# Eight 128x1024 tiles turned by DMA in place of TensorE, with the normed tiles in four homes

### Which function is being tuned?

```python
def reference(x, Wq, Wk, Wv, Wo, bo, Wg, bg, decay_param, w_gate, w_up, w_down):   # x: (4, 4096, 1024)
    xn = _layernorm(x, axis=-1)
    # linear attention with decay, M = 64
    decay = 0.9 + sigmoid(decay_param) * (0.999 - 0.9)
    q, k, v = xn @ Wq, xn @ Wk, xn @ Wv
    g = sigmoid(xn @ Wg + bg)[..., 0]
    # per token: S = decay * S + (g k)(g v)^T ;  out = q @ S
    s = outs @ Wo + bo
    # feed-forward, hidden 3072, integer weights with scale 1/127
    h = silu(xn @ w_gate.T / 127) * (xn @ w_up.T / 127)
    f = h @ w_down.T / 127
    return x + s * silu(f)
```

### What was edited?

Tiles 8 to 15 are no longer turned by TensorE and copied by ScalarE. A new stage `turn` on ScalarE waits for the tile's norm and requests a transposing DMA from the normed tile to `xnT`, with one semaphore for each of four homes. The normed tiles of 8, 9, 12 and 13 lie in the two `xnt` buffers; those of 10, 11, 14 and 15 are written in place, over the first half of the bytes of their own `xs` buffer. So x tiles 14 and 15 can be requested only when the turned tiles 10 and 11 have landed; SyncE waits for that and requests them, and tiles 12 and 13 stay with ScalarE. Norms 12 and 13 wait for the landings of tiles 8 and 9. The first `T_half` sum waits for the landings of tiles 12 to 15.

```diff
--- before.py
+++ after.py
@@ -149,14 +149,14 @@
     at = (7, 8, 9, 11, 12, 13, 15, 16)
     normed = [k + 2 for k in at]
     normed[1:3] = 11, 12
-    norms = {normed[j]: [("norm", 8 + j)] for j in range(1, 8)}
+    norms = {normed[j]: [("norm", 8 + j), ("turn", 8 + j)] for j in range(1, 8)}
+    norms[normed[1]].insert(1, ("turn", 8))
     for j in range(8):
         hook(at[j]).append(("stats", 8 + j))
     hook(9).append(("norm", 8))
     for j in range(8):
         if j < 4:
-            hook(max(normed[j], 10)).append(("x_load", 12 + j))
-        hook(at[j] + (4 if j < 3 else 3)).extend([("tr", 8 + j), ("ev", 8 + j)])
+            hook((10, 11, 12, 13)[j]).append(("x_load", 12 + j))
         hook(18 + j).extend([("kvg", 8 + j), ("kvg_ev", 8 + j)])
     hook(19).extend([("gu_pre", 24), ("gu_pre", 25)])
     hook(24).extend([("gu_pre", 26), ("gu_pre", 27), ("gu_pre", 28)])
@@ -268,6 +268,7 @@
         ld_const = sem("ld_const")
         ld_wa = sem("ld_wa")
         ld_wo = sem("ld_wo")
+        ld_xnT = [sem(f"ld_xnT{i}") for i in range(4)]
         ld_x = [sem(f"ld_x{i}") for i in range(8)]
         ld_xp = [sem(f"ld_xp{i}") for i in range(2)]
         ld_gate = [sem(f"ld_gate{i}") for i in range(NGU)]
@@ -356,10 +357,18 @@
             return (ld_x[i], 16) if i < 8 else (ld_x[i % NXS], 16 * (i // NXS))
 
         def xnT_by_act(i):
-            return i in (1, 6) or i >= 8
+            return i in (1, 6)
+
+        def xnt_home(i):
+
+            if i >= 8 and i % 4 >= 2:
+                return xs[i % 4][:].bitcast(F16)[:, 0:D]
+            return xnt[i % 2]
 
         def xnT_done(i):
 
+            if i >= 8:
+                return ld_xnT[i % 4], 16 * (i // 4 - 1)
             if xnT_by_act(i):
                 return act_xnT, sum(xnT_by_act(j) for j in range(i + 1))
             return dve_xnT, sum(not xnT_by_act(j) for j in range(i + 1))
@@ -373,7 +382,7 @@
             return sem_of[stage], i + 1
 
         side_bank, side_free, at = {}, {}, [None, None]
-        for n, unit in enumerate(u for u in order if u[0] in SIDE and not (u[0] == "tr" and u[1] < 8)):
+        for n, unit in enumerate(u for u in order if u[0] in SIDE and u[0] != "tr"):
             side_bank[unit] = bank[6 + n % 2]
             if at[n % 2]:
                 side_free[unit] = read_out(*at[n % 2])
@@ -1059,7 +1068,8 @@
                 elif stage == "T_half":
                     if i == 0:
                         v.wait_ge(pe_m4, 2 * (NPAIR - 1))
-                        v.wait_ge(*xnT_done(15))
+                        for j in range(12, 16):
+                            v.wait_ge(*xnT_done(j))
                     T_sum(1, i)
 
                 elif stage == "S_half":
@@ -1167,18 +1177,25 @@
 
                 if stage == "norm":
                     s.wait_ge(pool_nb, i + 1)
-                    if i >= 2:
-                        s.wait_ge(pe_tr, i - 1)
-                    s.activation(out=xnt[i % 2], in_=x_tile(i), func=AF.Identity,
+                    if 2 <= i < 10:
+                        s.wait_ge(pe_tr, min(i - 1, 8))
+                    elif i in (12, 13):
+                        s.wait_ge(*xnT_done(i - 4))
+                    s.activation(out=xnt_home(i), in_=x_tile(i), func=AF.Identity,
                                  scale=rs[:, i:i + 1], bias=nb[:, i:i + 1]).then_inc(act_norm, 1)
 
                 elif stage == "ev" and xnT_by_act(i):
                     s.wait_ge(pe_tr, i + 1)
+                    s.activation(out=bass.AP(xnT, (i % 8) * 128, [[NDC * NH, 128], [NH, NDC], [1, 128]]),
+                                 in_=side_bank["tr", i].bitcast(F16)[:], func=AF.Copy).then_inc(act_xnT, 1)
+
+                elif stage == "turn":
+                    s.wait_ge(act_norm, i + 1)
                     if i == 8:
                         s.wait_ge(pe_dprod, dprod(1, 6))
                         s.wait_ge(ld_tc[0], 16)
-                    s.activation(out=bass.AP(xnT, (i % 8) * 128, [[NDC * NH, 128], [NH, NDC], [1, 128]]),
-                                 in_=side_bank["tr", i].bitcast(F16)[:], func=AF.Copy).then_inc(act_xnT, 1)
+                    s.dma_start_transpose(out=bass.AP(xnT, (i % 8) * 128, [[NDC * NH, 128], [NH, NDC], [1, 128]]),
+                                          in_=xnt_home(i)).then_inc(xnT_done(i)[0], 16)
 
                 elif stage == "qkT":
                     c = i % 8
@@ -1243,7 +1260,7 @@
                     s.activation(out=m5[i % 2][:], in_=D_D[:], func=AF.Copy).then_inc(act_dseed, 1)
                 elif stage == "dsilu":
                     dsilu(*i)
-                elif stage == "x_load" and i >= 12:
+                elif stage == "x_load" and i in (12, 13):
                     s.wait_ge(act_norm, i - NXS + 1)
                     s.dma_start(out=x_tile(i), in_=xtm[i * 128:(i + 1) * 128, :]).then_inc(x_landed(i)[0], 16)
                 elif stage == "tcopy_act":
@@ -1356,8 +1373,10 @@
         @block.sync
         def _(y):
             for stage, i in order:
-                if stage == "x_load" and i < 12:
-                    if i >= 8:
+                if stage == "x_load" and i not in (12, 13):
+                    if i >= 14:
+                        y.wait_ge(*xnT_done(i - 4))
+                    elif i >= 8:
                         y.wait_ge((pe_m5, pe_m6, pe_m7, pe_m4)[i - 8], 2 * (NPAIR - 1))
                     y.dma_start(out=x_tile(i), in_=xtm[i * 128:(i + 1) * 128, :]).then_inc(x_landed(i)[0], 16)
                 elif stage == "res_load":
```

### Where does the old version spend its time?

The page is one execution under the profiler, slowest core; times in us unless marked ns, Lnnn a source line. Parts: engine busy times, 40 slices in busy tenths (PEclk is TensorE's granted clock), DMA queues, the critical chain, the costliest instruction groups (busy, mean ns, idle before and its releaser), DMA issues.

```text
span 507.9 us, 8818 instructions; the slowest of 8 cores (505.1 to 507.9 us)
## 1 busy us (share of the span) xinstructions
PE 488.8 (96%) x2722; PEld 238.7 (47%) x2722; DVE 359.8 (71%) x685; ACT 188.7 (37%) x297; POOL 129.4 (25%) x193
## 2 busy tenths in 40 slices
PE   4789999999999999999998999999999999999996
PEld 2355555555544444445554444444444444444442
DVE  4857777666677889987766767677777677966444
ACT  2534455555543331147512343343333442112111
POOL 2626322422226200646425321111111000000000
PEclk9999999999999999999999999999999999999999
DMA  7999999999999941297899996555656500042342
GB/s 213 225 119 154 152 158 139 135 175 149 140 157 196 161 134 61 68 258 216 248 175 207 168 182 98 84 85 83 85 85 87 77 1 0 22 146 90 97 145 83
DMA packets 37596, 66.77 MB, mean 131 GB/s; under 512 B 3311, under 2 KB 12911, under 8 KB 37552
## 3 DMA queue, kind: packets, MB, share of 16 engines
q0 software_dynamic: 18672, 36.19, 49.9%
q1 hardware_dynamic: 15072, 26.22, 16.5%
q10 hardware_dynamic: 3808, 3.81, 2.8%
HBM read 89.28 MB, written 8.39 MB: 192 GB/s over the span
## 4 chain that ended last, share of the span: by engine, by line
PE 85%; DVE 7%; DMA 4%; issue 2%; ACT 0%; POOL 0%; DVEq 0%; SPq 0%; ACTq 0%; POOLq 0%
PE bank L481 54%; PE bank L537 22%; DMA wa<-wall 2%; DMA xs<-xtm 2%; PE bank L643 2%; PE bank L661 1%; PE bank L549 1%; PE bank L473 1%; PE bank L625 1%; PE bank L463 1%; DVE S_w L733 1%; DVE S_w L769 1%; PE bank L666 1%; DVE gu L828 0%; DVE bst L883 0%
## 5 line engine op out<-in xcount | busy, mean ns | idle before, releaser
L481 PE MATMUL bank<-xs,S_w 128*128 128x512 f16 x552 | 139.1, 379 | 0.0
L481 PE MATMUL bank<-xnT,gu 128*128 128x512 f16 x368 | 94.4, 379 | 1.7 <-DVE S_w L733 1.7
L481 PEld LDWEIGHTS bank<-xs,S_w 128*128 128x128 f16 x552 | 52.5, 98 | 59.8
L1257 POOL DMA_DIRECT2D gu<-wgu x48 | 26.3, 548 | 186.2 <-PE bank L481 163.8
L1082 DVE TENSOR_TENSOR bank<-bank,m 128x512 f32<-128x512 f32 x46 | 32.2, 700 | 47.2 <-PE bank L481 47.1
L481 PEld LDWEIGHTS bank<-xnT,gu 128*128 128x128 f16 x368 | 34.9, 98 | 41.5 <-issue 1.8
L751 DVE SCALAR_TENSOR_TENSOR hT<-bank,sg_all 128x512 f16<-128x512 f32 x69 | 46.4, 686 | 5.0 <-PE bank L481 4.2
L1090 DVE TENSOR_TENSOR m<-bank,m 128x512 f32<-128x512 f32 x46 | 31.8, 691 | 23.5 <-PE bank L481 22.8
L481 PE MATMUL bank<-xs,gu 128*128 128x512 f16 x184 | 47.2, 379 | 0.2 <-DVE m L1090 0.2
L481 PE MATMUL bank<-xnT,S_w 128*128 128x512 f16 x184 | 47.2, 379 | 0.0
L1213 ACT ACTIVATE bank<-bank 128x512 f32<-128x512 f32 x46 | 26.8, 582 | 47.3 <-PE bank L481 47.3
(11 more groups left out here) (164 smaller groups left out, 720.7 us busy)
## 6 DMA issues: line engine op xcount, KB each, us to landing
gu<-wgu POOLq DMA_DIRECT2D x96, 256.0 KB, 7.9
xr<-xtm SPq DMA_DIRECT2D x16, 512.0 KB, 4.8
out<-xr SPq DMA_DIRECT2D x31, 256.0 KB, 2.5
wd<-wdt POOLq DMA_DIRECT2D x24, 256.0 KB, 10.4
xs<-xtm SPq DMA_DIRECT2D x8, 512.0 KB, 4.8
xr<-xpfm POOLq DMA_DIRECT2D x8, 512.0 KB, 11.0
hT<-gu SPq DMA_DIRECT2D x5, 512.0 KB, 12.5
wd<-xtm SPq DMA_DIRECT2D x4, 512.0 KB, 15.5
```

Source lines behind the costliest of these rows:

```text
L481: mm = pe.matmul(out=out[:], lhsT=weight(d), rhs=moving(d), start=(start and d == 0), stop=(d == 3), skip_group_check=True)
L1257: g.dma_start(out=gu[idx % NGU][:, 0:1024], in_=wgu[idx % NHC][:, 0:1024]).then_inc(ld_gate[idx % NGU], 16)
```

### How fast was the old version?

| | before |
|---|---|
| time, median of 3 runs | 508.78 us (508.62 to 508.86) |
| profiled execution | span 507.9 us (slowest of 8 cores; the others from 505.1 us) |
| TensorE busy | 488.8 us, 96% |
| VectorE busy | 359.8 us, 71% |
| ScalarE busy | 188.7 us, 37% |
| granted TensorE clock | 0.994 to 1.000 of full speed on all cores |
| busy share of the 16 DMA engines, 240 to 250 us | 0.96, at 260 GB/s |

### What was expected?

The prediction took TensorE to bound the kernel in the first down stage: 3.6 us gained from removed transposes, 2.0 us lost to a late tile 14, net -1.6 us, hence 507.1 us, between 505.0 and 513.0.

### Faster or slower?

New time over old: 1.0143, so slower.

The kernel after takes **516.48 us** (median of 4 runs, 514.72 to 517.88), the kernel before 508.82 us on the same chips: a ratio of 1.0143, with a 95% interval of 1.0114 to 1.0173. The medians differ by 7.7 us; 507.1 us had been forecast, and the time lies outside the forecast range. On the chips of the experiments the kernel before took 509.7 and 510.2 us, so that ratios, not times, are to be compared.

What follows compares the result with a forecast made beforehand.

Steps and rivals of the forecast that it cites:

- ScalarE's eight copies go too, but ScalarE isn't what the chain waits for.: First down stage: ScalarE's eight copies also go, but with no gain counted, since TensorE was taken to bound the kernel.
- Eight links of 0.45 us, 3.6 us, as the whole gain.: First down stage: eight links of transposes between TensorE's products, 0.45 us each, leave the chain, gaining 3.6 us.
- Tile 14 comes 3.4 us late, about 2 us of it reach TensorE.: Tile 14's buffer waits for turned tile 10 (landing 5.1 us); VectorE's idle time absorbs part, TensorE loses about 2 us.
- Near 514 us if a transfer takes 12.5 us.: Strongest contrary case: tile 14 comes 10.8 us late, VectorE and TensorE stand about 9 us; slower by over 0.2%: chance 0.39.

### Why was the prediction wrong?

**The main cause.** Each transposing DMA held ScalarE, which requested it. On the slowest core the eight requests took 1.2 to 3.8 us each, 17.9 us in all, where the eight PSUM copies that they replaced had taken 8.1 us; and they stand ahead of the step's silu or seed copy, where the copies had stood behind. The seed copy for product k = 16 (ScalarE's copy of the PSUM bank in which that product goes on adding) then came late, TensorE waited 4.6 to 6.1 us for it on every core, and its clock fell with the wait: twelve matmuls that take 2.75 us took 4.05 to 5.28. With plain copies in place of the transposing ones, requests of 0.6 us, the loss fell from 1.43% to 0.56%. With scratch work on ScalarE added to those plain copies, which made ScalarE's time about that of the slowest core's transposing requests (17.3 against 17.9 us), it came back to 1.20% (0.99 to 1.42), inside what the change itself shows (1.14 to 1.73), though nothing was transposed by DMA.

**"ScalarE's eight copies go too, but ScalarE isn't what the chain waits for."** This step failed. The prediction counted a transfer by its landing alone and gave the request no time, without a reason. The requests of x tiles on ScalarE did take only 0.34 us each in the trace before, but that trace also had a warning: on SyncE a request of a 256 KB store took 0.33 us in most cases and 3.50 us in one, and one of a 512 KB copy 8.36 us. ScalarE was 37% busy over the kernel, but 79% (7.94 of 10 us) from 235 to 245 us, with the seed ending at 236.94 where TensorE came to it at 237.62.

**Eight links of 0.45 us, 3.6 us, as the whole gain.** The links were read rightly, but not what a faster TensorE runs into. With one of eight transposes left in the kernel before and nothing else changed, which frees 3.1 us, the median core gained 1.6 us (505.8 against 507.4), and the time stayed: 0.9997 (0.9971 to 1.0024). On seven cores of the profiled execution TensorE had 0.9 us of new waits for ScalarE; on the slowest a late residual load held up two norms, for which TensorE waited 3.5 us. That TensorE led the chain of waits did not mean that the other engines had time to spare. From the silu of k = 11 over VectorE's product, sum and statistics, GpSimd's scale, norm 12 and the seed, the way back to TensorE was nearly as long as TensorE's own: 10.26 us from the silu's start at 226.68 to the seed's end at 236.94. In the kernel after that way took 13.90 us (228.34 to 242.24).

**Tile 14 comes 3.4 us late, about 2 us of it reach TensorE.** The price of the landing was too low: the turned tile 10 landed 7.9 us after its request began, in place of 5.1 us, and 3.1 us of that was the request itself. Still it wasn't what cost the time. On the slowest core the statistics of tile 14 began without waiting for the x tile, since VectorE was later still, behind ScalarE's silus; on the other cores they waited 0 to 1.0 us. (The sum itself is 0.1 us off: 508.8 - 1.6 is 507.2.)

**Near 514 us if a transfer takes 12.5 us.** The time came near this figure by luck, for another reason: VectorE stood at most 1.0 us for tile 14 on any core, where that way had 9 us.

**The account of the slowest core.** Up to k = 16 TensorE waited 5.58 us for the seed and 1.43 us for a product with a late silu, 7.0 us; five tiles' transposes fewer give 2.2 us back; that is 4.8 us. The twelve matmuls at the lower clock cost 2.25 us (5.00 - 2.75), and a second late product 1.30 us; three more tiles and a wait of 1.7 us that the execution before had before the second half give 3.0 us back. The sum is 5.3 us, and the profiled spans differ by 5.2 us (513.1 - 507.9). Left out are smaller terms that nearly cancel: this core came to the down stage 0.95 us earlier than the other, and lost 0.75 us there at k = 8, ahead of all that the change touches, and some 0.4 us in gaps up to k = 16. The profiled execution, at 514.72 us, was the fastest of the four; where the others lose up to 3.2 us more isn't known.

**What stays open.** With the plain copies and the seeds moved ahead of norms 12 and 13 the kernel was still 0.27% slower than before. Late silus, landings of x tiles (0.45 and 2.96 us of VectorE's time) and late residual loads all show there, and weren't told apart. Nor was it tried whether the change itself gains if SyncE requests the transposes.

By the Trainium skill, "DMA: Bandwidth & Descriptors", section "Issuing engines are not separate DMA queues", initiating a DMA costs a sequencer time that is usually small against the DMA itself. The transposing requests of this case weren't small: 1.2 to 3.8 us on the slowest core, within landings after 5.1 to 11.7 us.

### What carries over to other kernels?

Price a DMA twice, for the queue of the engine that requests it and for its landing, and look which instructions of that engine stand behind the request. Before work is taken off the engine that leads the chain, measure how early the others are at the next points where it waits for them (here the seed was 0.7 us early): what exceeds that turns into waiting. Copies that keep the waits while changing the request, and scratch work that keeps the request's time while dropping the transfer, tell the two prices apart.

### What did the runs show of the hardware that was not expected?

- A transposing request of 128x1024 fp16 took 1.23 to 3.79 us of ScalarE's sequencer on the slowest core and up to 4.17 us on another, a plain one to the same 256-byte pieces 0.60 to 0.67 us.
- What made transposing transfers late was the request, not the transfer. From the start of the request the medians over the eight cores are 7.8 and 6.5 us (from `xnt` and `xs`) when transposed, 7.0 and 5.3 us when copied; from the end of the request they are 5.7 and 4.5 us, against 6.4 and 4.7 us. The Trainium skill, "Advanced Engine Details and Errata", section "X-Bar Transpose (TRN2)", has transposing DMAs as fast as regular ones. Counted from the end of the request, these traces agree.
- A plain request is not always short: with the plain copies, the request of an x tile behind two of them took 0.33 to 2.49 us on ScalarE, by core, where it had taken 0.34 us.
- After a wait of 5.58 us TensorE came back at the lower clock: twelve matmuls took 5.00 us in place of 2.75. Shorter waits did so on some cores only: with plain copies a wait of 2.5 us was followed by 4.44 us on one core and by 2.75 us on two others.
